# LayerNorm statistics of the first out-projection half: running sums on VectorE and two f32 matmuls

## The diff under test

Half 0 of the out-projection no longer issues statistics matmuls for each tile. `add_up`, taken out of the FFN's `ffn_down`, adds each tile to `YS` and its square to `YQ` on VectorE. `flush(True)` and the first `next(blk)` behind half 0 are gone from there; after tile 2 of half 1, two f32 matmuls with `AVGF` put the mean and the mean square into banks 4 and 5, and the norm's first step follows. The step of the norm in the middle of that tile is skipped. Half 1 keeps its statistics matmuls.

```diff
--- before.py
+++ after.py
@@ -575,7 +575,8 @@
     W("tensor", sh_tok[1])
     W("vector", pack_tok[(2, 2)])
     c_proj(0, range(DT))
-    shift_taps(2, pack_groups(2, range(3, NG), acc))
+    acc_last = pack_groups(2, range(3, NG), acc)
+    shift_taps(2, acc_last)
     W("gpsimd", pack_tok[(2, NG - 1)])
     wx_tok = {}
     for i in range(6):
@@ -636,7 +637,8 @@
                 W("tensor", yp_tok[(w, j)])
             if j == 8:
                 flush()
-                next(beside, None)
+                if (w, t) != (1, 2):
+                    next(beside, None)
             tp = mm(pb[b][:, 0:512], wt[:, j * 128:(j + 1) * 128],
                     XPj(j, PAD + 512 * w, PAD + 512 * w + 512),
                     j == 0, j == DT - 1, inc=(j == DT - 1))
@@ -650,8 +652,29 @@
         W("scalar", sq_free[sl])
         tq = A(lambda e: e.activation(out=SQ[sl], in_=YW(w, t), func=AF.Square))
         bs, bq = STB[w]
-        stat_mms(bs, YW(w, t), ya_tok[(w, t)], bq, SQ[sl], tq, t == 0, t == DT - 1, sl)
+        if w == 0:
+            add_up(YW(w, t), ya_tok[(w, t)], tq, sl, t == 0, acc_last)
+        else:
+            stat_mms(bs, YW(w, t), ya_tok[(w, t)], bq, SQ[sl], tq, t == 0, t == DT - 1, sl)
         return tp
+
+    y_tok = {}
+
+    def add_up(y, ty, tq, sl, first, free_tok):
+
+        W("vector", ty)
+        if first:
+            W("vector", free_tok)
+            y_tok["s"] = V(lambda e: e.tensor_copy(out=YS, in_=y))
+            W("vector", tq)
+            y_tok["q"] = V(lambda e: e.tensor_copy(out=YQ, in_=SQ[sl]))
+        else:
+            W("vector", y_tok["s"])
+            y_tok["s"] = V(lambda e: e.tensor_add(out=YS, in0=YS, in1=y))
+            W("vector", tq)
+            W("vector", y_tok["q"])
+            y_tok["q"] = V(lambda e: e.tensor_add(out=YQ, in0=YQ, in1=SQ[sl]))
+        sq_free[sl] = y_tok["q"]
 
     def rstd_chain(bs, bq, tok_m, mean_sq_src, free_tok):
 
@@ -739,11 +762,15 @@
         ring_free(N_WO + t, out_proj(1, t))
     for t in range(12, DT):
         out_proj(0, t)
-    flush(True)
     blk = norm_block(0, 4, False, False)
-    next(blk)
     for t in range(2, DT):
         tp = out_proj(1, t, blk)
+        if t == 2:
+            W("tensor", y_tok["s"])
+            mm(pb[4][:, 0:512], AVGF, YS, True, True)
+            W("tensor", y_tok["q"])
+            st_tok[5] = mm(pb[5][:, 0:512], AVGF, YQ, True, True, inc=True)
+            next(blk)
         if t < 8:
             ring_free(N_WO + t, tp)
         elif t >= 14:
@@ -810,8 +837,6 @@
             else:
                 up_evict(w, i, b, tp, tg)
             next(beside, None)
-
-    y_tok = {}
 
     def ffn_down(w, t):
         base = N_FF + w * FFN + 2 * IT
@@ -835,19 +860,7 @@
         W("scalar", ty)
         W("scalar", sq_free[sl])
         tq = A(lambda e: e.activation(out=SQ[sl], in_=YW(w, t), func=AF.Square))
-        W("vector", ty)
-        if t == 0:
-            W("vector", ln_free[0])
-            y_tok["s"] = V(lambda e: e.tensor_copy(out=YS, in_=YW(w, t)))
-            W("vector", tq)
-            y_tok["q"] = V(lambda e: e.tensor_copy(out=YQ, in_=SQ[sl]))
-        else:
-            W("vector", y_tok["s"])
-            y_tok["s"] = V(lambda e: e.tensor_add(out=YS, in0=YS, in1=YW(w, t)))
-            W("vector", tq)
-            W("vector", y_tok["q"])
-            y_tok["q"] = V(lambda e: e.tensor_add(out=YQ, in0=YQ, in1=SQ[sl]))
-        sq_free[sl] = y_tok["q"]
+        add_up(YW(w, t), ty, tq, sl, t == 0, ln_free[0])
 
     o_dr = d_out.rearrange("p (j c) -> p j c", j=DT)
```

## What the kernel has to compute

```python
def attn(x):                                  # x: (4, 2048, 2048)
    x_proj = x @ proj_in_w.T + proj_in_b
    delta = softplus(x_proj @ B_w.T)          # state size 16
    # h = h * sigmoid(A) + x_t * delta_t ;  y_t = h.sum(1) @ C_w.T + D_param * x_t
    y = scan(step, h0, (x_proj, delta))
    return y @ proj_out_w.T + proj_out_b + x
def ffn(x):                                   # 2048 -> 8192 -> 2048
    fuse = silu((x @ w_gate) * s_gate) * ((x @ w_up) * s_up)
    return (fuse @ w_down) * s_down
x = x + layernorm(attn(layernorm(x)))
x = x + layernorm(ffn(layernorm(x)))
```

## Where the time went without the edit

| | before |
|---|---|
| time, median of 3 (range) | 1803.51 us (1802.57 to 1803.76) |
| profiled execution: its own time | 1803.88 us |
| its span, slowest core | 1802.3 us |
| spans of the 8 cores | 1793.7 to 1802.3 us |
| TensorE matmul (PE) busy | 1682.1 us, 93% |
| VectorE (DVE) busy | 404.6 us, 22% |
| ScalarE (ACT) busy | 256.9 us, 14% |
| TensorE's share of the chain that ended last | 90% |

### Its profile

One profiled execution on the slowest core, in us unless ns is written; L12 is line 12 of the kernel. 1 busy time (PEld: TensorE's weight loads), 2 busy tenths in 40 slices (PEclk: granted clock), 3 DMA queues, 4 the chain that ended last, 5 costly groups with the idle time before them and its releaser, 6 DMA issues.

```text
span 1802.3 us, 21036 instructions; the slowest of 8 cores (1793.7 to 1802.3 us)
## 1 busy us (share of the span) xinstructions
PE 1682.1 (93%) x7992; PEld 786.8 (44%) x7992; DVE 404.6 (22%) x736; ACT 256.9 (14%) x416; POOL 222.1 (12%) x422
## 2 busy tenths in 40 slices
PE   4849998998999999999999999999999999999991
PEld 2426653443444444444444444444444444444440
DVE  5341153284551110111010002511101110001005
ACT  2422200232220101010010002101010101101000
POOL 0000000000111111111111111111111111111100
PEclk8969998999999999999999999999999999999996
DMA  8408304122444444444444444744444444444422
GB/s 196 104 7 130 63 7 81 24 71 82 142 152 152 152 152 152 152 152 152 153 153 152 153 155 150 242 152 152 152 152 152 152 152 152 152 155 153 152 90 93
DMA packets 72610, 238.47 MB, mean 132 GB/s; under 512 B 7872, under 2 KB 14784, under 8 KB 72512
## 3 DMA queue, kind: packets, MB, share of 16 engines
q0 software_dynamic: 60192, 219.18, 38.4%
q1 hardware_dynamic: 11600, 17.57, 3.1%
q10 hardware_dynamic: 720, 0.36, 0.1%
HBM read 145.59 MB, written 8.39 MB: 85 GB/s over the span
## 4 chain that ended last, share of the span: by engine, by line
PE 90%; DVE 3%; issue 2%; DMA 2%; ACT 2%; SPq 0%; DVEq 0%; POOL 0%; ACTq 0%; POOLq 0%
PE pb L100 90%; DMA RING<-w_in_t 1%; DMA XT<-xT 1%; DVE PKF L445 1%; ACT PK L441 1%; DMA ACCS<-ACCB 0%; DVE XT L881 0%; SPq L547 0%; ACT XP L376 0%; DVE XP L562 0%; DVE T L874 0%; DVE XN L359 0%; DVE XN L645 0%; DVE T L878 0%; DVE PKF L436 0%
## 5 line engine op out<-in xcount | busy, mean ns | idle before, releaser
L100 PE MATMUL pb<-XN,RING 128*128 128x512 bf16 (+2 forms) x4864 | 1014.6, 371 | 38.6 <-ACT XP L376 26.8
L100 PEld LDWEIGHTS pb<-XN,RING 128*128 128x128 bf16 x4864 | 477.8, 98 | 572.7 <-issue 48.2
L100 PE MATMUL pb<-FUS,RING 128*128 128x512 bf16 x2048 | 442.4, 379 | 0.0
L100 PEld LDWEIGHTS pb<-FUS,RING 128*128 128x128 bf16 x2048 | 200.4, 98 | 241.6
L775 DVE SCALAR_TENSOR_TENSOR FUS<-pb,COLS,GS 128x512 bf16<-128x512 f32 x128 | 96.1, 751 | 715.4 <-PE pb L100 687.9
L228 POOL DMA_DIRECT2D RING<-wgu_t x256 | 135.7, 531 | 816.9 <-PE pb L100 801.7
L768 ACT ACTIVATE GS<-pb,COLS 128x512 f32<-128x512 f32 x128 | 88.2, 689 | 738.2 <-PE pb L100 709.2
L228 POOL DMA_DIRECT2D RING<-wd_t x128 | 67.8, 530 | 374.2 <-PE pb L100 368.3
L846 DVE TENSOR_TENSOR YS<-YS,XN 128x512 f32<-128x512 f32 x30 | 20.8, 692 | 371.0 <-ACT XN L831 371.0
L100 PE MATMUL pb<-XP,RING 128*128 128x512 bf16 (+2 forms) x368 | 83.4, 381 | 1.6 <-ACT VAR L663 1.5
L831 ACT ACTIVATE XN<-pb,COLS 128x512 bf16<-128x512 f32 x32 | 22.0, 688 | 402.2 <-PE pb L100 402.2
(11 more groups left out here) (70 smaller groups left out, 453.7 us busy)
## 6 DMA issues: line engine op xcount, KB each, us to landing
RING<-wgu_t POOLq DMA_DIRECT2D x256, 512.0 KB, 3.6
RING<-wd_t POOLq DMA_DIRECT2D x128, 512.0 KB, 3.6
RING<-w_in_t POOLq DMA_DIRECT2D x16, 512.0 KB, 12.2
out_xT<-XT SPq DMA_DIRECT2D x16, 512.0 KB, 3.3
XT<-xT SPq DMA_DIRECT2D x8, 720.0 KB, 11.0
RING<-w_out_t POOLq DMA_DIRECT2D x10, 512.0 KB, 5.1
WX<-w_out_t POOLq DMA_DIRECT2D x6, 512.0 KB, 15.6
XT<-xT SPq DMA_DIRECT2D x4, 608.0 KB, 13.7
```

The costliest lines, as they stand in the source:

```text
L100: e.matmul(o, l, r, start=st, stop=sp))
```

## Timing with the edit

The edit hardly moved the run time (-0.32%).

The kernel takes 1797.66 us with the change (median of 6 runs), against 1803.48 us before (median of 6, measured beside it): a ratio of 0.9968 with a 95% interval of 0.9954 to 0.9981, or 5.8 us less.

What follows compares the result with a forecast made beforehand. The prediction took TensorE to set the pace where the change acts, with VectorE full in the norm's second half. Its terms, 6.3 - 1.2 + 1.5 - 1.8 = 4.8 us, gave 1798.7 us, range 1794.5 to 1802.0 us.

Steps and rivals of the forecast that it cites:

- 30 removed matmuls: Half 0's tiles, TensorE-paced: 30 of 32 removed bf16 statistics matmuls count, 0.21 us each, a gain of 6.3 us.
- The two sums a tile: Half 0's tiles: two added VectorE operations, 0.69 us each, fit its idle time in a tile of some 3.5 us.
- The two f32 matmuls: Added statistics matmuls on TensorE: 0.59 us each, a cost of about 1.2 us.
- No longer draining at the half's end: Half 0's end: TensorE no longer waits for the last tile's eviction and square; 1.5 us gain, variance wait stays.
- The later norm: Norm starts one out-projection tile later, its VectorE chain perhaps 4 us earlier in time; 1.8 us more waiting charged.
- The step that put the later start on the gaining side: Half 0's end: sums needed one tile later, so TensorE skips waiting for the last eviction and square; 1.5 us gain.
- The way to a slower kernel: Late norm: TensorE's 7.5 us of eviction waits double and more, clock falling; about 1808 us, slower by over 0.2% 0.08.

## Review

### Why the prediction was right

The forecast was 1798.7 us, 4.8 us faster, and the kernel takes 1797.66 us, 5.8 us faster (ratio 0.9968, interval 0.9954 to 0.9981).

The main cause is the one that carried the sum: TensorE sets the pace in the tiles of the first half, and two statistics matmuls a tile are gone from it. The evictions of these tiles follow each other at 3.45 us in place of 3.88 us, and the stretch that holds them (from the end of `c_proj`, the step ahead of tile 2, to VectorE's eviction of the half's last tile; mean of eight cores) goes from 61.6 to 55.9 us, which is about 13 pairs of matmuls at 0.43 us. With only two such matmuls a tile put back into the changed kernel, sums and all, the stretch is 61.3 us again and the kernel takes 1805.8 us. The sums on VectorE by themselves, with the f32 matmuls and the norm at the half's end, give 1796.8 us; the later start of the norm alone gives 1803.9 us against 1804.0 us before.

Term by term:

- 30 removed matmuls were put at 6.3 us. That holds: 13 pairs show as 5.7 us in the tiles, and two more (0.86 us) stood at the half's end.
- The two sums a tile were to fit into VectorE's idle time. They do: 0.69 us each, and 1.06 us of idle time is left before each eviction. By the Trainium skill ("VectorE: DVE Perf Modes", the section on the TRN2 errata) an f32 add of N elements takes (N+151)/0.96 ns, 691 ns for 512; the 691 to 694 ns of the trace agree, though the tile added is bf16 here.
- The two f32 matmuls were put at 1.2 us and take 1.72 us. This term was mis-sized: 592 ns is the length of one row in the profile, and each f32 matmul leaves two. The count in the profile of before told it, four rows for two matmuls. Start to start, one takes 0.86 us, four times the 0.216 us of a bf16 one. The Trainium skill ("FP8 and Floating Point Precision", TensorE Precision Notes) says that true FP32 takes four passes through the array; the trace agrees.
- No longer draining at the half's end was put at 1.5 us, with the wait for the variance left as it was. That wait is 1.5 us in both. The two shorter waits (0.57 and 0.40 us) went, and so did the fall of the clock: before, on seven of the eight cores the 24 matmuls behind these waits took 7.03 us, and on the eighth, where the clock did not fall, 5.34 us. That is 1.7 us from the clock and 1.0 us from waits, more than the 1.5 us forecast.
- The later norm was charged with 1.8 us. It does cost waiting: TensorE waits 1.4 us for the norm's first square, a wait that was not there before, because by the code two steps of the norm now follow each other without half a tile of matmuls between them; its waits for evictions are 5.3 to 5.7 us on six of the eight cores, against 5.1 us on seven with the sums but the norm at its old place. With the sums, the later start makes the stretch from the half's last eviction to the last one of the second half 0.9 us longer (72.0 against 71.1 us); without them it is 1.0 us longer (72.9 against 71.9 us), but most of that is a clock that fell on three cores behind the norm. In the whole time this can't be told from nothing. So the 1.8 us is not shown as a size: the later start with the sums costs 0.9 us net of what it saves.

The step that put the later start on the gaining side as a way to save a drain was thus right in its parts and empty in their sum: the gain at the half's end, the f32 matmuls and the later waits cancel, and that stretch is 71.9 us before and 72.0 us after. That it came out so near to what the forecast's terms give for it (1.5 us for the drain and 0.8 us for the two pairs that stood there, less 1.2 and 1.8 us: a loss of 0.7 us) is in part luck: the f32 matmuls were put half a microsecond too low and the drain more than a microsecond, and the forecast had no term for the clock at the norm's end. There the 16 matmuls behind the last wait for VectorE took 4.73 to 5.30 us on all eight cores before, and 3.61 us on seven after (5.30 us on the slowest). What is left is the price of the matmuls.

The way to a slower kernel, waits for evictions that double from 7.5 us, did not come about: they are 6.9 us on the slowest core, with the new wait 8.3 us.

With the sums but the norm at its old place the waits for evictions are 5.1 us, 1.8 us less than on the changed kernel's slowest core. Most of the 1.8 us belongs to that core: on six others these waits are 5.3 to 5.7 us. On the slowest the clock fell late: 16 matmuls took 4.52 us and the wait behind them 2.48 us, where on another core of the same execution they took 6.03 and 0.97 us, 7.00 us in both cases. The difference comes behind that wait, where the next 16 matmuls took 5.30 us on the one core and 3.61 us on the other. Open is what makes the clock fall early on one core and late on another.

### What to carry to other kernels

Where TensorE issues without gaps, any matmul that another engine with idle time can stand in for is worth its full issue time, here 0.43 us a tile for 1.4 us of VectorE work; count the slots that lie in full stretches, not all of them. Price a matmul from the distance of its starts to the next ones', and check how many rows one instruction leaves, before taking a duration from a row. Moving a step later to spare a drain must be charged with the waits that the step's successors get; try it apart from the rest. Look at all cores before reading one core's waits: a clock that falls while another engine sets the pace shortens the wait and costs nothing (6.03 + 0.97 us against 4.52 + 2.48 us), and one that falls behind it costs 1.7 us.

### What the runs showed of the hardware

The granted clock of TensorE fell after some gaps and not after others like them. Before the change, after waits of 0.57, 0.40 and 1.53 us, parted by single bf16 matmuls, it was 0.76 in the next full 5 us on one core, and it stayed at 1.00 on another core of the same execution after the same three waits. With the later start alone, after one wait of 2.5 to 2.6 us, it fell on seven cores (to 0.66 in the next 5 us on one of them) and stayed at 1.00 on the eighth. After 1.87 and 1.54 us with the f32 pair between them, and after one wait of 1.54 us with the f32 pair ahead of it, it stayed at 1.00 on all eight cores. So the length of the waits does not settle it, and what does is not shown.

The clock's two levels are 1.2 and 2.4 GHz; a fall of this kind took 16 matmuls from 3.61 to 5.30 us and 24 from 5.34 to 7.03 us, 1.7 us in both cases, behind waits of 1.53 us as of 2.63 us.

An f32 matmul of 128x128 by 128x512 took 0.86 us from its start to that of the next, four times the 0.216 us of a bf16 one, and left two rows of 592 ns in the profile.
